# Top-32 cross attention in film_conv: other operations on VectorE, another order per unit, another end

## The edit

VectorE loses the copies of `carry`; their waits go to the last instruction of a group. `shift` (minus mean times reciprocal deviation) is computed by two small GpSimd instructions instead of one on VectorE. FiLM and flip of a unit are done one unit later than before: on ScalarE the FiLM copies of unit u-2 stand between the denominators of unit u-1, and the exponentials of unit u now stand before `rest` of unit u-1; TensorE and GpSimd follow this order. At the end, the FiLM products of the last two units rotate over five banks, and the last unit is modulated and flipped sequence by sequence. The last step on the convolution's kernel moves into the last unit's third round.

```diff
+                TURN = [S[0], S[1], S[2], S[3], FB]
+                def film_bank(u, j):
+                    return FB if u < UNITS - 2 else TURN[(4 * (u - UNITS + 2) + j) % 5]
+                def flip_bank(u):
+                    return KV if u < UNITS - 1 else XA
...
 # GpSimd
+                            nc.gpsimd.tensor_scalar(shift[:, u % 2, 0, :], mv[:, u % 2, :, 0], -1.0, None,
+                                                    ALU.mult).then_inc(minus_sb, 1)
...
+                            nc.gpsimd.tensor_tensor(shift[:, u % 2, 1, :], shift[:, u % 2, 0, :], rstd[:, u % 2, 1, :],
+                                                    ALU.mult).then_inc(shift_sb, 1)
...
+                        for u in range(UNITS):
+                            root(u)
                             if u < COARSE:
                                 kernel_products(u)
+                            if u >= 2:
+                                modulated(u - 2)
+                            if u >= 1:
                                 chosen(u - 1)
-                            if u >= 1:
-                                modulated(u - 1)
+                                weighted_norm(u - 1)
+                        weighted_norm(UNITS - 1)
+                        pool.wait_ge(u2_sb, UNITS)
+                        modulated(UNITS - 2)
...
 # ScalarE
+                        for u in range(UNITS):
+                            for j in range(4):
+                                if u >= 1:
+                                    denominators(u - 1, [j])
+                                if u >= 2:
+                                    film_out(u - 2, j)
+                            if u + 1 < UNITS:
+                                projected(u + 1)
+                            exponentials(u)
                             if u >= 2:
                                 flipped(u - 2)
-                            if u + 1 < UNITS:
-                                projected(u + 1)
                             if u >= 1:
                                 rest(u - 1)
-                            if u < UNITS:
-                                exponentials(u)
-                                normed(u)
+                            normed(u)
                             if u >= 1:
-                                filmed(u - 1)
-                        flipped(UNITS - 1)
+                                values(u - 1)
+                                attended(u - 1)
+                        denominators(LAST)
+                        for j in range(4):
+                            rest(LAST, [j])
+                            film_out(LAST - 1, j)
+                            if j == 1:
+                                values(LAST)
+                        attended(LAST)
+                        film_out(LAST, 0)
+                        film_out(LAST, 1)
+                        flipped(LAST - 1)
+                        film_out(LAST, 2)
+                        film_out(LAST, 3)
+                        flipped(LAST)
...
 # VectorE
-                                carry(g)
                             elif r >= 1:
                                 dve.wait_ge(left_sb, 8 * u + 2 * (r - 1) + g + 1)
-                                carry(g)
                             for j in (2 * g, 2 * g + 1):
                                 for h in range(heads):
+                                    if g == 1 and j == 3 and h == heads - 1:
+                                        dve.wait_ge(top_sb, 8 * u + 2 * r + 1)
                                     last = nc.vector.max(top[:, u % 2, j, h, 8 * r:8 * r + 8], source(u, r, j, h))
...
-                            dve.wait_ge(top_sb, 8 * u + 2 * r + g + 1)
-                            if r == 0 and u >= 2:
-                                dve.wait_ge(exl_sb, 4 * (u - 1))
-                            carry(g)
                             for j in (2 * g, 2 * g + 1):
                                 for h in range(heads):
+                                    if g == 0 and j == 1 and h == heads - 1:
+                                        dve.wait_ge(top_sb, 8 * u + 2 * r + 2)
...
-                                if r == 1:
-                                    shifted(u)
-                                    if u >= 1:
-                                        weights(u - 1)
+                                if r == 1 and u >= 1:
+                                    weights(u - 1)
...
+                            for j in range(4):
+                                dve.wait_ge(film_sb, 4 * u + j + 1)
+                                nc.vector.tensor_tensor(xg_last[:, j, :], xh[:, u % 2, j, :], film[:, j, 0:DM],
+                                                        ALU.mult).then_inc(u3_sb, 1)
+                                dve.wait_ge(u3_sb, u + j + 1)
+                                nc.vector.tensor_tensor(xg_last[:, j, :], xg_last[:, j, :], film[:, j, DM:2 * DM],
+                                                        ALU.add).then_inc(u_sb, 1)
...
 # TensorE
+                        for u in range(1, UNITS):
+                            more = u + 1 < UNITS
+                            if u >= 2:
+                                film_of(u - 2, [0])
+                            if more:
+                                turn(u + 1)
+                            if u >= 2:
+                                film_of(u - 2, [1])
+                            if more:
+                                project_keys(u + 1)
+                            if u >= 2:
+                                film_of(u - 2, [2, 3])
+                            if more:
+                                project_queries(u + 1)
+                            if u >= 2:
+                                flip(u - 2)
+                            if more:
+                                scores(u + 1)
+                            values(u - 1)
+                            attend(u - 1)
+                            contexts(u - 1)
+                        LAST = UNITS - 1
+                        film_of(LAST - 1, (0, 1))
+                        values(LAST)
+                        film_of(LAST - 1, (2, 3))
+                        attend(LAST)
+                        contexts(LAST)
+                        film_of(LAST, (0, 1))
+                        flip(LAST - 1)
+                        film_of(LAST, (2, 3))
+                        flip_last()
```

More of the change, by code:

```diff
@@ L2932, in film_conv @@
                     event(n) for n in ("film_ps", "film_sb", "u1_sb", "u2_sb", "u3_sb", "u_sb", "flip_ps", "flip_sb"))
-                halves, moments, var_eps, rstd_sb, shift_sb, xh_sb = (
-                    event(n) for n in ("halves", "moments", "var_eps", "rstd", "shift", "xhat"))
+                halves, moments, var_eps, minus_sb, rstd_sb, shift_sb, xh_sb = (
+                    event(n) for n in ("halves", "moments", "var_eps", "minus", "rstd", "shift", "xhat"))
                 ones_set = event("ones_set")
@@ L3042, in exponentials, with denominators @@
                             last.then_inc(ex_sb, 1)
-                        def denominators(u):
+                        def denominators(u, sequences=range(4)):
                             act.wait_ge(top_sb, 8 * u + 8)
@@ L3047, in denominators @@
                                 act.wait_ge(rden_sb, u)
-                            for j in range(4):
+                            for j in sequences:
                                 for h in range(heads):
@@ L3052, in denominators, with rest @@
                                                                 accum_out=den[:, 0, j, h:h + 1])
-                            last.then_inc(den_sb, 1)
-                        def rest(u):
-                            for j in range(4):
+                                if j == 3:
+                                    last.then_inc(den_sb, 1)
+                        def rest(u, sequences=range(4)):
+                            for j in sequences:
                                 i = 4 * u + j
@@ L3088, in filmed, with film_out @@
                             nc.scalar.activation(cT[:].rearrange("p j q -> p (j q)"), QC[:], ACT.Copy).then_inc(c_sb, 1)
-                            if u >= 1:
+                        def film_out(u, j):
+                            if u >= 1 and j == 0:
                                 act.wait_ge(u_sb, u)
[L3091 to L3095, removed]
+                            if u == UNITS - 1 and j == 0:
+                                act.wait_ge(kz_sb, COARSE)
+                            act.wait_ge(film_ps, 4 * u + j + 1)
+                            bank = film_bank(u, j)
+                            nc.scalar.activation(film[:, j, :], bank[:, 0:2 * DM], ACT.Copy)
+                            nc.scalar.activation(FO[:, 4 * u + j, :], bank[:, 2 * DM:4 * DM],
+                                                 ACT.Copy).then_inc(film_sb, 1)
                         def flipped(u):
```

(29 more changed lines are left out.)

83 lines of the change are left out of this document (33 added, 50 removed).

## What the kernel has to compute

```python
q, k, v = x @ Wq, ctx @ Wk, ctx @ Wv           # 4 heads of 32
s = q k^T / sqrt(32) + key mask                # per sequence and head 128 x 128
s = where(s >= 32nd largest of its row, s, -inf)
c = softmax(s) @ v, summed over the heads with a gate
film_in, film_out = c @ W_film + b             # 2 x 2*DM columns
u = layernorm(x) * g_in + b_in
u = u * film_in[scale] + film_in[shift]
y = s4d(u)                                     # causal convolution over the sequence
```

## Baseline

| what | value |
|---|---|
| time, median of 3 runs | 3140.16 us (3131.76 to 3142.49) |
| time of the profiled execution, its span | 3129.11 us, 3127.3 us |
| busy over the span | PE 2682.1, DVE 1927.8, ACT 1380.7, GpSimd 1365.6 us |
| 276 to 560 us (284 us), busy | PE 162.99, DVE 266.28, ACT 154.86, GpSimd 160.50 us |
| 560 to 584 us (24 us), busy | PE 16.37, DVE 7.58, ACT 13.02, GpSimd 5.58 us |

### Profiler output for the unedited kernel

The page is one execution under the profiler, slowest core; times in us unless marked ns, Lnnn a source line. Parts: engine busy times, 40 slices in busy tenths (PEclk is TensorE's granted clock), DMA queues, the critical chain, the costliest instruction groups (busy, mean ns, idle before and its releaser), DMA issues. The chain is left out here.

```text
span 3127.3 us, 78252 instructions
## 1 busy us (share of the span) xinstructions
PE 2682.1 (86%) x31745; PEld 1906.2 (61%) x31745; DVE 1927.8 (62%) x5040; ACT 1380.7 (44%) x3101; POOL 1365.6 (44%) x1474
## 2 busy tenths in 40 slices
PE   7894566666779997999999997998989999989986
PEld 4552333344446775565899985666367777765665
DVE  6888999355764444666544444564866666645665
ACT  4453555354445654444322223553144444435554
POOL 4773666173311222444233343553853333434556
PEclk9997777787889999999899997998999999999998
DMA  3000000400000001000000000001000000000000
GB/s 108 2 2 1 1 1 1 111 10 7 1 19 17 2 2 42 2 3 3 8 1 1 1 8 11 2 3 45 0 6 2 3 2 2 2 9 2 3 5 24
DMA packets 25796, 37.16 MB, mean 12 GB/s; under 512 B 760, under 2 KB 22656, under 8 KB 24576
## 3 DMA queue, kind: packets, MB, share of 16 engines
q1 hardware_dynamic: 25440, 32.16, 3.4%
HBM read 29.93 MB, written 2.23 MB: 10 GB/s over the span
## 5 line engine op out<-in xcount | busy, mean ns | idle before, releaser
L1501 POOL TENSOR_TENSOR L_attn__qk<-L_attn__turned 128x512 f32<-128x512 f32 x128 | 161.5, 1272 | 287.3 <-DVE L_attn__turned L1624 287.3
L4664 PE MATMUL psum<-L_ffn__e_hT,weights 128*128 128x256 f32 x1024 | 244.3, 382 | 0.0
L1033 DVE TENSOR_REDUCE L_xattn__nm<-psum 128x8 bf16<-128x1024 f32 x128 | 156.4, 1225 | 138.3 <-PE psum L1251 132.1
L1624 DVE TENSOR_TENSOR L_attn__turned<-psum,weights 128x1024 f32<-128x1024 f32 x128 | 153.4, 1219 | 94.0 <-PE psum L1737 89.2
L4664 PEld LDWEIGHTS psum<-L_ffn__e_hT,weights 128*128 128x128 f32 x1024 | 186.7, 192 | 20.2
L4511 DVE TENSOR_TENSOR L_ffn__e_a<-L_ffn__e_sg,psum 128x512 f32<-128x512 f32 x128 | 88.1, 688 | 176.0 <-ACT L_ffn__e_sg L4503 175.9
L4503 ACT ACTIVATE L_ffn__e_sg<-psum 128x512 f32<-128x512 f32 x128 | 76.4, 597 | 258.4 <-PE psum L4664 258.4
L966 ACT ACTIVATE L_xattn__pT<-psum 128x1024 f32<-128x1024 f32 x128 | 124.1, 1021 | 56.1 <-PE psum L1279 56.1
L1737 PE MATMUL psum<-L_attn__xT,weights 128*128 128x256 f32 x512 | 136.0, 399 | 3.9 <-DVE L_attn__turned L1624 3.2
L4677 PEld LDWEIGHTS psum<-weights,L_ffn__e_a 128*128 128x128 f32 x1024 | 134.4, 192 | 7.2 <-DVE L_ffn__e_a L4511 0.7
L4677 PE MATMUL psum<-weights,L_ffn__e_a 128*128 128x128 f32 x1024 | 135.1, 275 | 0.5 <-DVE L_ffn__e_a L4511 0.5
(11 more groups left out here) (682 smaller groups left out, 7525.8 us busy)
## 6 DMA issues: line engine op xcount, KB each, us to landing
L_xattn__conv_toeplitz<-s4d_kernel SPq DMA_DIRECT2D x5, 1024.0 KB, 10.9
weights<-pack SPq DMA_DIRECT2D x1, 3328.0 KB, 12.6
weights<-pack SPq DMA_DIRECT2D x1, 3140.0 KB, 10.0
weights<-s4d_kernel SPq DMA_DIRECT2D x3, 1024.0 KB, 9.1
L_attn__bias_tables<-pack SPq DMA_DIRECT2D x1, 2048.0 KB, 9.9
out_dram<-X SPq DMA_DIRECT2D x8, 256.0 KB, 2.3
weights<-pack SPq DMA_DIRECT2D x1, 1603.5 KB, 15.0
ctxT<-ctxT_in SPq DMA_DIRECT2D x1, 1536.0 KB, 12.0
```

What stands on the lines that cost most here:

```text
L1033: nc.vector.tensor_reduce(nm[:, n % 2, :].rearrange("p (g c) -> p g c", g=4)[:, 2 * u:2 * u + 2, 0:4], scores[u].rearrange("p g (i q) -> p ...
L1501: nc.gpsimd.tensor_tensor(qk[:, p % 2, u], turned[:, g % 2, :, 0:2 * P], turned[:, g % 2, :, 2 * P:4 * P], ALU.add).then_inc(qk_sb, 1)
L1624: nc.vector.tensor_tensor(turned[:, g % 2], proj[u % 2].unsqueeze(1).to_broadcast([P, 2, 4 * P]), k.w(name + "rope").rearrange("p (t q) -> ...
L4664: last = nc.tensor.matmul(bank[g % 2][:, 256 * c:256 * c + 256], k.w(name + w)[:, o:o + P], hT, start=True, stop=True)
```

## A guess before measuring

Two loops of nearly equal length, VectorE's and that of ScalarE and TensorE, were taken to bound the eight units. Units 25 us plus end 10 us gave 35 us, hence 3106 us, with 3085 to 3124 us 8 times in 10.

## Measured

The changed kernel takes 3112.35 us, the median of 7 runs (3089.92 to 3120.14), against 3140.16 us (3131.76 to 3143.99, 7 runs): a ratio of 0.99 with a 95% interval of 0.9869 to 0.993. The profiled execution took 3089.92 us, which is the fastest of the seven, and so it flatters the change: its span is 39.4 us shorter, the medians differ by 27.8 us. Two later sets on other chips gave 0.9888 (0.9863 to 0.9913) and 0.9893 (0.9868 to 0.9918).

A forecast was written before the change was run, and what follows sets the result against it.

The forecast's parts named there:

- Two loops, both must shrink: Eight units: two loops of nearly equal length bound them; a shorter VectorE alone would only wait longer for ScalarE's denominators.
- The sum of the units, 25 us: Eight units: copies 8 us, shift 9.3 us and VectorE's wait for the denominators 8.1 us, nearly all to show.
- The copies: VectorE in the units: 120 copies hold 16.2 us but overlap their neighbours; about half, 8 us, counted as gain.
- The shift: VectorE in the units: taking the shift off VectorE gives back 9.3 us.
- The end, 10 us: Last unit to convolution: denominators ahead of unit 6's FiLM products, last steps overlapped by sequence; 10 us counted, not 16.85.
- The estimate that both loops come to 33 us: Units: ScalarE and TensorE's loop falls from 36.8 to about 33 us, about what VectorE then needs.
- the 35 us: Whole kernel: predicted total gain, 25 us from the units plus 10 us from the end.
- behind the convolution's start: From the convolution's start to the kernel's end: nothing changes.
- The feared outcome, 3152 us: Units: GpSimd's subtractions start later, loop 39 us, units cost 18 us more, end gives 6; slower by over 0.3%: 0.04.

## Afterwards

### Why the prediction was right, and what it sized wrong

The forecast was 34 us faster, 3106 us; measured were 3112.35 us, 27.8 us faster by the medians.

**The cause.** In the new order ScalarE no longer stands in line for the FiLM products of the unit before, while VectorE waits for its denominators. With the new order alone, and the copies and the shift left on VectorE, the kernel took 3111.8 us beside 3105.9 us for the whole change and 3136.5 us before: 24.7 of 30.6 us. In that sum the new end is about 11 us: with the old end put back the kernel took 3116.9 us. In the profile of the changed kernel VectorE's waits for the denominators, 8.1 us before, are gone from the units. The order's share also holds what it did for VectorE by the way: the shift shrank (below) and the waits for the scores went.

**Two loops, both must shrink: right.** The forecast said that a shorter VectorE would only wait longer. With VectorE's relief alone (no copies, the shift on GpSimd) the kernel took 3141.9 us, 5.4 us more than the 3136.5 us before: VectorE waited instead. The two extra instructions made GpSimd's chain 0.43 us longer in each unit, which would account for 3.4 of the 5.4 us. The same relief on top of the new order brought 5.9 us by the medians, which is within the noise of the two.

**The sum of the units, 25 us: met, but by terms that were wrong both ways.** In the profiled execution the eight units gave 25.1 us. That the total fits so well is partly luck.
The copies were taken as 8 us, half of their 16.2 us of rows. Put back where VectorE alone was the bound they cost 0.69 us a unit, 5.5 us.
The shift was taken as 9.3 us of VectorE's work to be moved away. That term was wrong. Six of the eight shifts took 1.49 us and ended within 0.02 us of a kernel product of GpSimd; the other two, with no product beside them, took 0.15 us. Left on VectorE in the new order all eight took 0.15 us, so the new order, in which no product stood beside any of them, removed nearly all of the cost, and the move to GpSimd had 1.2 us to gain in eight units. Part of the wait came back under another name: VectorE's product of the weights, 0.16 us in the units before, took 0.74 to 0.93 us in six of them, 3.8 us in all.
Not counted at all were VectorE's waits for the scores within the units, 4.7 us before and none after. They made up for the shift.

**The end, 10 us: the right size.** It is 11.0 us by the run with the old end, and 14.9 us between the profiles of before and after, where the wait before the reciprocal fell from 16.85 to 3.62 us. There the kernel before ran at a granted clock of 0.50 from 555 to 572 us and of 0.76 from then to the convolution, the changed one at 0.80 from its reciprocal on. That this is the difference is argued and not shown.

**The estimate that both loops come to 33 us: not in every execution.** With granted clocks of 0.71 to 0.84 in the later units they take 32.3 to 32.5 us, and VectorE waits for the denominators at most 2.6 us in all of them. In another execution of the same kernel, at 0.60 to 0.70, units took 34.7 and 36.95 us, VectorE waited 21.5 us for the denominators, 4.8 of them in the end, and the stage gained 25.8 us and not 37.2. One FiLM product took 1.12 us at the high clock and 2.08 us at the low one, and with these products left out the units took 32.4 us even at 0.60 to 0.66: the low clock acts through TensorE's part of that loop. The forecast had the clock before it (0.72 over the units) and priced the loop at one length.

This is one part of what is missing from the 35 us. Another lies behind the convolution's start, where the forecast had no change: the same kernel took 2526.9, 2531.7 and 2533.6 us from there to its end in three profiled executions. The shortest of them belongs to the fastest of the seven timed runs. How the 22 us between that run and the median divide among the two is not shown, as no execution of median length was profiled.

The Trainium skill, "SBUF — State Buffer", section "Who interferes with whom", says that a VectorE instruction with two SBUF inputs contends with a GpSimd instruction that reads SBUF. It would have raised the question about the shift's row beforehand; the trace agrees with it (1.49 us beside a product, 0.15 us alone).

The feared outcome, 3152 us because the exponentials now stand ahead of the rest, did not come. With the rest first again, the copy that frees the flip's bank ahead of both, and TensorE's scores behind its weighted sums, the kernel took 3097.6 us beside 3102.4 us: nothing is lost by the order chosen that could be told apart. The exponentials' place alone was not tried.

Open is what decides the clock of an execution in this stage; no run here varied that alone.

### What to carry to other kernels

Where two loops are nearly equal, price each at the low and at the high TensorE clock: the loop with TensorE in it had two lengths here, 32.3 us and 34.7 to 36.95 us a unit, and the gain that the fastest profile showed was paid in full only in some executions. A small VectorE instruction with a long row is to be held against GpSimd's timeline first: if both end together, moving it in time may be enough, as it was here. And a copy that frees a shared bank goes to the front of its engine's order: with one such copy, 0.6 to 0.7 us long, behind some 12 us of ScalarE's rest and exponentials instead of ahead of them, the kernel took 3131.5 and not 3097.6 us.

### What was not expected of the hardware

VectorE's shift, two SBUF inputs of 128x4, lasted 1.49 us beside a 2.34 us product of GpSimd and ended 0.01 us after it; with no product beside it, it lasted 0.15 us. MAX8 and MATCH_REPLACE8, of which many run beside GpSimd's products, kept 276 and 273 ns on average. A column copy with a row of 142 ns added 46 ns to VectorE's time, or an estimated 0.06 us once the shorter weights' product of that run is counted.
